# Tile 14 in halves, an earlier compaction, later orders and clock fillers in a graph layer with neighbour quantiles

## Chip, cores and metric

The kernel runs on one core of a Trainium2 chip. The metric is the device time of one execution in microseconds, and the median of several executions counts. One of them is profiled.

## What is computed

`x` holds 2048 rows of 128 floats and `adj` is a 2048 × 2048 matrix of integers with about four nonzeros in a row. Each row keeps some of its neighbours (all but every m-th), and for each feature the three quartiles among the kept neighbours are averaged. The result is mixed with the row's own features, multiplied by a 128 × 128 weight, and added to `b` and to `x`:

```python
mask = A != 0
rank = jnp.cumsum(mask.astype(jnp.int32), axis=1) - 1
num_nbr = mask.sum(axis=1)
m_i = jnp.where(num_nbr > T, jnp.ceil(num_nbr / K).astype(jnp.int32), jnp.int32(1))   # T = 5, K = 2
keep = mask & ~(mask & ((rank + 1) % m_i[:, None] == 0))
n_keep = keep.sum(axis=1)
svals = jnp.sort(jnp.where(keep[:, :, None], x[None, :, :], big), axis=1)
for q in (0.25, 0.5, 0.75):
    idx = jnp.maximum(jnp.ceil(q * n_keep).astype(jnp.int32) - 1, 0)
    agg = agg + w_q * jnp.take_along_axis(svals, idx[:, None, None], axis=1)[:, 0, :]
agg = jnp.where((n_keep > 0)[:, None], agg, 0)
out = (0.5 * agg + 0.5 * x) @ W.T + b + x
```

With few neighbours, m is 1 and nothing is kept. So only rows with six or more neighbours need a gather, and all other rows are a plain product, called the base.

## The kernel before

The order of everything is written out by hand, one list of instructions per engine, with semaphores between them. Each engine works its list strictly in order.

**Tiles.** The adjacency is read in 16 tiles of 128 rows, 1 MB each, by DMAs that SP queues far ahead into a ring of eight buffers (`A`). Tile 15, the last, is read in two halves of 1024 columns. For each tile, ScalarE makes a mask of zeros and ones and counts the nonzeros (`mask`, `cnt`, L544; the second half of tile 15 at L554 with `cntr`). TensorE folds the mask into 512 codes per row (`ps_code`, L730 and L732), and VectorE finds the highest codes with MAX8 (`search`, L858). `keys` turns codes into records (`masked`, `rec`), and `classify` compares the counts with the limits of four classes of rows: S, M, L and X by rising number of neighbours. From it TensorE computes with `earlier` how many rows of the class stand before each row, and `place` turns that into one-hot columns (`slot`, `hot`). `compact` multiplies one-hots and records, so that the rows that need work stand together in `ps_recA`, `ps_recB` (classes S and M) and `ps_recC` (L and X).

**Batches and phases.** `classify`, `earlier`, `keys` and `place` work on batches of tiles from the table `BATCHES`, the last two being tiles 13 and 14 together and tile 15. S and M rows are compacted in four phases F1 to F4; F4 covers tiles 13 to 15. L and X rows are compacted over all tiles, L in two parts.

**From a phase to its result.** `highest` takes the neighbours' keys of a phase (`tops`), `chosen_from` spreads them on TensorE, and `neighbours` turns them into indices (`nb`, `nbL`, `nbX`). POOL gathers the rows of `x` by indirect DMAs (`gather_m`, `gather_s`, `gather_l`, L445), TensorE transposes them (`turned`, into `ps_t`), ScalarE copies them scaled to `pM`, `pS`, `pL`, `pX` (`picked`), and VectorE's sorting networks (`net_m`, `net_s`, `net_l`, `net_x`) make the quartiles in `work`. TensorE multiplies with the weights (`summed`, L719), ScalarE copies to `y` (`finished`), and POOL adds the rows to the output by an indirect DMA (L483), once for each of five ends: E1, E2, E3, E_L and E4. The first such scatter waits until the base is stored.

**The base.** After the last compaction TensorE transposes `x` (`base_turn`), ScalarE copies it (`base_turned`), TensorE multiplies (`base_make`), ScalarE copies the result (`base_made`) and SP stores it. Fillers are products of zeros that nothing reads (`keep_busy`, L737, two after the codes of tiles 4 to 13). At the end, VectorE's `left_over` finds rows that fitted nowhere; they would be computed one by one.

## Time and profile before

| | us |
|---|---|
| median of 3 runs (lowest, highest) | 81.8 (81.62, 82.48) |
| the profiled execution's own time | 82.58 |
| its span in the trace | 80.7 |
| busy: TensorE, VectorE, ScalarE, POOL | 49.5, 46.7, 45.4, 42.3 |
| data moved by DMA | 20.72 MB, 257 GB/s in the mean |

The span runs from the first to the last instruction of the profiled execution; 1.9 us of its own time lie around it. No engine is busy for more than 61% of the span, so busy shares alone don't tell what bounds it. The order of waits does.

### The profile page before, as it was taken

The page shows a single profiled execution, that of the slowest core. Times are in us where ns is not written, and L with a number is a line of the kernel's source. Part 1 is how long each engine was busy: PE and PEld are TensorE (multiplying, and loading weights), DVE is VectorE, ACT ScalarE, POOL GpSimd, SP SyncE. Part 2 cuts the span into 40 slices and gives each one's busy share as a digit, 9 for nine tenths or more (in the row PEclk, how much of TensorE's full clock was granted, in tenths as well). Part 3 has the DMA queues.
Part 4 walks back from the last instruction along what each step waited for, and adds up shares of the span by engine and source line. Part 5 has one row for each costly group of instructions (what it writes and reads, how often), then busy time and mean ns, then how long its engine had stood idle before and what let it go on. Part 6 is the DMA issues. An engine that isn't in the chain of part 4 may idle for free.

```text
span 80.7 us, 1273 instructions
## 1 busy us (share of the span) xinstructions
PE 49.5 (61%) x367; PEld 29.6 (37%) x367; DVE 46.7 (58%) x233; ACT 45.4 (56%) x75; POOL 42.3 (52%) x55
## 2 busy tenths in 40 slices
PE   0050980999768797839676769569993951555000
PEld 0020220445422354424343423448982940533000
DVE  3000044099673397763699287978999599992000
ACT  6609639777897758098859396146676541013000
POOL 6997630000028682008777428780887788835700
PEclk9999999659999999999999999999999999755555
DMA  0899999999999999999999994111185613331020
GB/s 16 289 398 389 408 447 406 443 414 435 414 431 406 431 388 357 401 408 422 422 376 364 368 379 157 49 47 33 53 245 144 182 39 25 30 30 10 4 18 0
DMA packets 7321, 20.72 MB, mean 257 GB/s; under 512 B 1314, under 2 KB 4338, under 8 KB 5394
## 3 DMA queue, kind: packets, MB, share of 16 engines
q1 hardware_dynamic: 5666, 19.18, 60.7%
q0 software_dynamic: 1648, 1.46, 8.6%
q8 instruction: 3, 0.05, 0.3%
q14 instruction: 4, 0.03, 0.1%
HBM read 19.63 MB, written 1.38 MB: 260 GB/s over the span
## 4 chain that ended last, share of the span: by engine, by line
DMA 46%; DVE 15%; PE 13%; issue 8%; SPq 6%; ACT 3%; POOL 2%; POOLq 1%
DMA A<-adj_dram 46%; SPq L383 3%; PE ps_recA L686 2%; PE ps_recB L686 2%; DVE codes L858 2%; PE ps_recA L719 2%; POOL out_dram L483 2%; PE ps_t L696 1%; PE ps_code L730 1%; PE ps_code L675 1%; DVE small L1029 1%; DVE large L1031 1%; PE ps_misc L609 1%; ACT diagw L577 1%; DVE hot L898 1%
## 5 line engine op out<-in xcount | busy, mean ns | idle before, releaser
L544 ACT ACTIVATE mask<-A 128x2048 f16<-128x2048 uint32 (+1 forms) x16 | 29.7, 1855 | 12.7 <-DMA A<-adj_dram 12.7
L445 POOL DMA_INDIRECT g<-x_dram,nb x19 | 20.9, 1100 | 25.7 <-issue 17.3
L730 PE MATMUL ps_code<-mask,diags 128*128 128x512 f16 x64 | 18.9, 421 | 10.8 <-ACT mask L544 10.7
L858 DVE MAX8 codes<-ps_code 128x8 int16<-128x128 f32 x64 | 14.2, 285 | 17.6 <-PE ps_code L732 17.5
L730 PEld LDWEIGHTS ps_code<-mask,diags 128*128 128x128 f16 x64 | 5.3, 103 | 19.8 <-ACT mask L544 14.8
L483 POOL DMA_INDIRECT out_dram<-y,endrow x5 | 8.0, 1592 | 3.4 <-ACT y L537 1.7
L732 PE MATMUL ps_code<-groups,hc 128*128 128x512 f16 x16 | 6.6, 411 | 0.0
L737 PE MATMUL ps_t<-zeros,hc 128*128 128x512 f16 x20 | 5.9, 379 | 0.0
L445 POOL DMA_INDIRECT gL<-x_dram,nbL x3 | 3.0, 997 | 2.6 <-DVE nbL L906 2.0
L719 PE MATMUL ps_recB<-wT,work 128*128 128x128 f32 x12 | 2.5, 359 | 2.5 <-issue 2.5
L696 PE MATMUL ps_t<-ident,g 126*128 126x126 f32 (+1 forms) x19 | 3.3, 279 | 1.0 <-DMA g<-x_dram,nb 1.0
L898 DVE TENSOR_SCALAR hot<-hc,slot 128x200 f16<-128x200 f16 x16 | 3.7, 275 | 0.3
L719 PE MATMUL ps_recA<-wT,work 128*128 128x128 f32 x18 | 3.3, 331 | 1.0 <-DVE work L1004 1.0
L609 PEld LDWEIGHTS ps_misc<-ge,ones 128*128 128x128 f16 x41 | 2.6, 100 | 2.7 <-issue 1.9
L521 ACT ACTIVATE pM<-ps_t 128x378 f32<-128x378 f32 (+1 forms) x4 | 1.9, 464 | 2.7 <-PE ps_t L696 2.7
L719 PEld LDWEIGHTS ps_recA<-wT,work 128*128 128x128 f32 x18 | 2.9, 236 | 1.3 <-DVE work L1004 1.3
L605 PE MATMUL ps_misc<-zeros,hc 128*128 128x512 f16 x1 | 0.6, 585 | 4.1 <-ACT ntri L506 4.1
L719 PEld LDWEIGHTS ps_recB<-wT,work 128*128 128x128 f32 x12 | 2.1, 259 | 2.7 <-issue 2.7
L544 ACT ACTIVATION_READ_ACCUMULATOR mask<-A 128x1 f32 x16 | 3.0, 186 | 0.0
L609 PE MATMUL ps_misc<-ge,ones 128*128 128x4 f16 (+14 forms) x41 | 2.8, 168 | 0.2
L537 ACT COPY y<-ps_recB 128x128 f32<-128x128 f32 x2 | 0.5, 267 | 4.2 <-PE ps_recB L719 4.2
L510 ACT COPY xT<-ps_code 128x512 f32<-128x512 f32 x4 | 2.2, 593 | 1.2 <-PE ps_code L675 1.2
(162 smaller groups left out, 104.5 us busy)
## 6 DMA issues: line engine op xcount, KB each, us to landing
A<-adj_dram SPq DMA_DIRECT2D x15, 1024.0 KB, 17.9
A<-adj_dram SPq DMA_DIRECT2D x2, 512.0 KB, 21.0
out_dram<-base SPq DMA_DIRECT2D x4, 256.0 KB
g<-x_dram,nb POOLq DMA_INDIRECT x19, 5.8
hc<-hconst_dram SPq DMA_DIRECT2D x1, 166.5 KB, 5.9
out_dram<-y,endrow POOLq DMA_INDIRECT x5, 3.2
hc<-hconst_dram SPq DMA_DIRECT2D x1, 66.0 KB, 1.9
wsb<-w_dram SPq DMA_DIRECT2D x1, 64.0 KB, 6.7
```

The source lines that it names most:

```text
L445: G.indirect_dma_start(to, None, x[:, :], bass.IndirectOffsetOnAxis(ap=index.bitcast(U32), axis=0), bounds_check=N - 1, oob_is_err=False). ...
L483: G.indirect_dma_start(out[:, :], bass.IndirectOffsetOnAxis(ap=endrow[:, e:e + 1].bitcast(U32), axis=0), y[:, e, :], None, bounds_check=N ...
L544: nc.scalar.activation(mask[:, t % MASKS, 0:w], A[:, t % RING, 0:w].bitcast(U32), ACT.Sign, accum_out=cnt[:, t:t + 1]).then_inc(s_mask, 1)
L609: return pe.matmul(to, left, right, start=False, stop=True, skip_group_check=True)
L686: last = pe.matmul(to[:, j * D:(j + 1) * D], xT[:, (4 * k + j) * P:(4 * k + j + 1) * P], wTi[:], start=False, stop=True, skip_group_check= ...
L696: last = pe.transpose(ps_t[:, i % 2, j * rows:(j + 1) * rows], u, ident[0:rows, 0:rows])
L719: last = pe.matmul(finish[e % 2], work[:, PARTS * e + k, :], wT[:], start=(k == 0), stop=(k == PARTS - 1))
L730: pe.matmul(ps_code[:, t % 2, :], diags[:, q, :], mask[:, t % MASKS, q * GROUPS:(q + 1) * GROUPS], start=(q == 0), stop=False)
L732: pe.matmul(ps_code[:, t % 2, :], ID, groups[:], start=False, stop=True).then_inc(s_code, 1)
L737: pe.matmul(ps_t[:, bank, :], ID, zeros[:], start=True, stop=True, skip_group_check=True)
L858: last = V.max(codes[:, t, 8 * q:8 * q + 8], ps_code[:, t % 2, q * GQ:(q + 1) * GQ])
L898: V.tensor_scalar(hot[:, t, c:], hc[:, H_SLOT + c:H_MASK], slot[:, t:t + 1], None, ALU.is_equal).then_inc(s_hot, 1)
```

## The change

Five things change.

1. Tile 14 is read and masked in two halves too (`HALVED = 14`), and `cntr` has a column for each of tiles 14 and 15. TensorE waits for the second half ahead of its third product, and `classify` adds the two counts for each batch that ends with tile 14 or 15.
2. `keys` has its own table `KEYED`: tile 13 alone, then tiles 14 and 15 together. `compact` waits for the records tile by tile.
3. TensorE compacts tile 12 ahead of the codes of tile 13. VectorE does `net_s(0)` and `classify(7)` earlier, and `classify(8)` ahead of `place(7)`.
4. In the late part, F4's `highest` and `neighbours` go ahead of the second part of L, and POOL sends F4's M gathers ahead of the last L and X gathers. TensorE's and ScalarE's orders change with that: the `diagw` copies stand ahead of the base, the product that reads them behind the sums, and `turned(7)` (the X rows) between the sums of E1 and E2.
5. TensorE runs 8 products of zeros ahead of E_L's sum and 3 ahead of E4's (`keep_clock`).

```diff
+KEYED = BATCHES[:7] + ((13, 14), (14, 16))
+HALVED = 14
...
-                if t == NT - 1:
+                if t >= HALVED:
                     sp.dma_start(A[:, t % RING, 0:HALF], adj[t * P:(t + 1) * P, 0:HALF]).then_inc(s_adj[t], 16)
-                    sp.dma_start(A[:, t % RING, HALF:], adj[t * P:(t + 1) * P, HALF:]).then_inc(s_rest, 16)
+                    sp.dma_start(A[:, t % RING, HALF:], adj[t * P:(t + 1) * P, HALF:]).then_inc(s_rest[t - HALVED], 16)
...
             gather_s(F3)
+            pool.wait_ge(s_nb[F4], 1)
+            gather_m(F4)
             gather_l(1)
             pool.wait_ge(s_nbX, 1)
             gather(gX[0:XP, :], nbX[0:XP, :], s_gX)
-            pool.wait_ge(s_nb[F4], 1)
-            gather_m(F4)
             gather_s(F4)
...
-                w = HALF if t == NT - 1 else N
+                w = HALF if t >= HALVED else N
...
+                if t >= HALVED:
+                    act.wait_ge(s_rest[t - HALVED], 16)
+                    nc.scalar.activation(mask[:, t % MASKS, HALF:], A[:, t % RING, HALF:].bitcast(U32), ACT.Sign,
+                                         accum_out=cntr[:, t - HALVED:t - HALVED + 1]).then_inc(s_maskr, 1)
...
-                pe.wait_ge(s_rec, i + 1)
...
                     pe.wait_ge(s_hot, t + 1)
+                    pe.wait_ge(s_rec, sum(t >= z for _, z in KEYED) + 1)
...
+            def keep_clock(n):
+
+                pe.wait_ge(s_btc, NT // 4)
+                for _ in range(n):
+                    pe.matmul(ps_code[:, 0, :], ID, zeros[:], start=True, stop=True, skip_group_check=True)
+
             for t in range(NT):
+                if t == 13:
+                    compact(6)
                 pe.wait_ge(s_mask, t + 1)
...
-                    if t == NT - 1 and q == BITS // 2:
-                        pe.wait_ge(s_maskr, 1)
+                    if t >= HALVED and q == BITS // 2:
+                        pe.wait_ge(s_maskr, t - HALVED + 1)
...
             base_turn(0)
+            chosen_from(F4)
             base_turn(1)
-            chosen_from(F4)
+            pe.wait_ge(s_nb[F4], 1)
             l_from(1)
...
             turned(9, *s_units(F4), P)
+            keep_clock(8)
             pe.wait_ge(s_aggL, 1)
             pe.wait_ge(s_aggX, 1)
             summed(E_L)
-            pe.wait_ge(s_aggM, 2)
+            keep_clock(3)
+            pe.wait_ge(s_aggM, AGG_M + 1)
             pe.wait_ge(s_aggS, 3)
             summed(E4)
...
+            net_s(0, pS1[:], [E1])
             highest(F3)
             neighbours(F3)
+            classify(7)
             search(13)
-            net_s(0, pS1[:], [E1])
-            classify(7)
+            keys(7)
             search(14)
-            keys(7)
+            classify(8)
             place(7)
-            classify(8)
             search(15)
             keys(8)
             place(8)
+            highest(F4)
             dve.wait_ge(s_putL, 2)
             highest_l(LX_ROWS)
-            highest(F4)
+            neighbours(F4)
             second_l(LX_ROWS)
```

VectorE from the search of tile 13 to that of tile 15, before (`codes` is a search, `ge` a `classify`, `slot` and `hot` a `place`):

```order
L858 MAX codes<-ps_code 128x8 x4
L959 TENSOR_TENSOR highs<-pS 128x2x64
L960 TENSOR_TENSOR work<-pS 128x2x64
L962 TENSOR_TENSOR work<-highs 128x64
L870 TENSOR_TENSOR ge<-cnt,cc 128x5x2
L858 MAX codes<-ps_code 128x8 x4
L884 TENSOR_TENSOR masked<-codes,hc 128x256
L887 TENSOR_TENSOR rec<-masked,hc 128x2x128
L895 TENSOR_REDUCE slot<-ps_misc 128x2
L898 TENSOR_SCALAR hot<-hc,slot 128x200 x2
L868 TENSOR_TENSOR cnt<-cnt,cntr 128x1
L870 TENSOR_TENSOR ge<-cnt,cc 128x5
```

and now, from the `classify` of tiles 13 and 14 on:

```order
L881 TENSOR_TENSOR cnt<-cnt,cntr 128x1
L884 TENSOR_TENSOR ge<-cnt,cc 128x5x2
L871 MAX codes<-ps_code 128x8 x4
L898 TENSOR_TENSOR masked<-codes,hc 128x128
L901 TENSOR_TENSOR rec<-masked,hc 128x128
L871 MAX codes<-ps_code 128x8 x4
L881 TENSOR_TENSOR cnt<-cnt,cntr 128x1
L884 TENSOR_TENSOR ge<-cnt,cc 128x5
L909 TENSOR_REDUCE slot<-ps_misc 128x2
L912 TENSOR_SCALAR hot<-hc,slot 128x200 x2
L871 MAX codes<-ps_code 128x8 x4
```

The `classify` of tiles 13 and 14 moved ahead of both searches, the network out of this stretch, and the keys of tile 14 behind the last search.

POOL's gathers, before and then now (`g` of 126 rows are M gathers, of 128 rows S gathers; the first two rows are F3's):

```order
L445 DMA g<-x_dram,nb 126x128 x3
L445 DMA g<-x_dram,nb 128x128 x2
L445 DMA gL<-x_dram,nbL 128x128
L445 DMA gX<-x_dram,nbX 126x128
L445 DMA g<-x_dram,nb 126x128 x2
L445 DMA g<-x_dram,nb 128x128 x2
```

```order
L448 DMA g<-x_dram,nb 126x128 x3
L448 DMA g<-x_dram,nb 128x128 x2
L448 DMA g<-x_dram,nb 126x128 x2
L448 DMA gL<-x_dram,nbL 128x128
L448 DMA gX<-x_dram,nbX 126x128
L448 DMA g<-x_dram,nb 128x128 x2
```

The L and X gathers moved behind F4's two M gathers.

TensorE's end, from the transposes of the L picks to the product of E4, now:

```order
L699 MATMUL ps_t<-ident,gL 128x128 x3
L722 MATMUL ps_recA<-wT,work 128x128 x3
L699 MATMUL ps_t<-ident,gX 128x126
L722 MATMUL ps_recB<-wT,work 128x128 x3
L722 MATMUL ps_recA<-wT,work 128x128 x3
L612 MATMUL ps_misc<-diagw,ones 128x27
L699 MATMUL ps_t<-ident,g 128x126 x2
L699 MATMUL ps_t<-ident,g 128x128 x2
L730 MATMUL ps_code<-zeros,hc 128x512 x8
L722 MATMUL ps_recB<-wT,work 128x128 x3
L730 MATMUL ps_code<-zeros,hc 128x512 x3
L722 MATMUL ps_recA<-wT,work 128x128 x3
```

Before, the `diagw` row stood ahead of the first of these, the `gX` row was the second, and the two rows of zeros were not there.

## Rows read from the trace of the kernel before

**Rows 1.** The page: engines and granted clock in 40 slices, and the chain's lines

```profile
PE   0050980999768797839676769569993951555000
...
PEclk9999999659999999999999999999999999755555
...
DMA A<-adj_dram 46%; SPq L383 3%; PE ps_recA L686 2%; PE ps_recB L686 2%; DVE codes L858 2%; PE ps_recA L719 2%; POOL out_dram L483 2%; PE ps_t L696 1%; PE ps_code L730 1%; PE ps_code L675 1%; DVE small L1029 1%; DVE large L1031 1%; PE ps_misc L609 1%; ACT diagw L577 1%; DVE hot L898 1%
```

**Rows 2.** ScalarE in order of time: start, us, instruction, [idle before, what ended it]

```profile
42.31 1.91 ACT L544 ACTIVATE mask<-A 128x2048 f16<-128x2048 uint32 x1 [0.89 <-DMA A<-adj_dram]
...
45.60 1.91 ACT L544 ACTIVATE mask<-A 128x2048 f16<-128x2048 uint32 x1 [1.29 <-DMA A<-adj_dram]
47.42 0.19 ACT L544 ACTIVATION_READ_ACCUMULATOR mask<-A 128x1 f32 x1
...
48.55 1.05 ACT L554 ACTIVATE mask<-A 128x1024 f16<-128x1024 uint32 x1
49.51 0.19 ACT L554 ACTIVATION_READ_ACCUMULATOR mask<-A 128x1 f32 x1
```

**Rows 3.** SP's issues of tile 15's halves, and their times to landing

```profile
26.65 0.33 SPq L380 DMA_DIRECT2D A<-adj_dram  x1
27.02 0.43 SPq L381 DMA_DIRECT2D A<-adj_dram  x1
...
DMA to landing us min/median/max: 20.4/20.4/20.4
...
DMA to landing us min/median/max: 21.5/21.5/21.5
```

**Rows 4.** VectorE in order of time, tile 12's one-hot and the last search

```profile
44.30 0.27 DVE L898 TENSOR_SCALAR hot<-hc,slot 128x200 f16<-128x200 f16 x1
...
51.26 0.89 DVE L858 MAX8 codes<-ps_code 128x8 int16<-128x128 f32 x4
```

**Rows 5.** TensorE in order of time, codes of tile 13 and 15

```profile
44.37 1.04 PE L730 MATMUL ps_code<-mask,diags 128*128 128x512 f16 x4 [0.79 <-ACT mask L544]
...
50.19 0.38 PE L732 MATMUL ps_code<-groups,hc 128*128 128x512 f16 x1
```

**Rows 6.** VectorE in order of time, from the last compaction to the last network

```profile
53.54 0.30 DVE L926 MAX8 tl<-ps_recC 73x8 f32<-73x128 f32 x1 [0.48 <-PE ps_recC L644]
...
55.38 0.17 DVE L906 TENSOR_REDUCE nbL<-prodL 128x1 int32<-128x17 f32 x1
...
56.82 0.74 DVE L992 TENSOR_TENSOR work<-pM 128x567 f32<-128x567 f32 x1
...
63.71 0.36 DVE L1008 TENSOR_TENSOR lt<-pL 128x192 f32<-128x192 f32 x1 [0.95 <-ACT pL L521]
...
71.70 0.23 DVE L962 TENSOR_TENSOR work<-highs 128x64 f32<-128x64 f32 x1
```

**Rows 7.** POOL in order of time, two gathers and the last scatter; all scatters together

```profile
56.34 0.99 POOL L445 DMA_INDIRECT gL<-x_dram,nbL  x1 [1.98 <-DVE nbL L906]
57.63 1.54 POOL L445 DMA_INDIRECT gX<-x_dram,nbX  x1 [0.30 <-issue]
...
74.73 1.55 POOL L483 DMA_INDIRECT out_dram<-y,endrow  x1 [1.06 <-ACT fbn L596]
...
L483 POOL DMA_INDIRECT out_dram<-y,endrow x5 | 8.0, 1592 | 3.4 <-ACT y L537 1.7
```

**Rows 8.** TensorE in order of time, the products of E1, E_L and E4

```profile
63.10 0.83 PE L719 MATMUL ps_recA<-wT,work 128*128 128x128 f32 x6
...
69.42 1.62 PE L719 MATMUL ps_recB<-wT,work 128*128 128x128 f32 x6 [2.52 <-issue]
72.03 1.62 PE L719 MATMUL ps_recA<-wT,work 128*128 128x128 f32 x6 [0.99 <-DVE work L1004]
```

**Rows 9.** DMA issues at 56 to 58 us: KB each, us to landing

```profile
gL<-x_dram,nbL POOLq DMA_INDIRECT x1, 2.5
...
gX<-x_dram,nbX POOLq DMA_INDIRECT x1, 3.8
```

More of the change, by code:

```diff
@@ L179, in build @@
         cnt = sb("cnt", [P, NT], F32)
-        cntr = sb("cntr", [P, 1], F32)
+        cntr = sb("cntr", [P, NT - HALVED], F32)
         ge = sb("ge", [P, 5, NT], F16)
@@ L297, in build @@
         s_x = sem("s_x")
-        s_rest = sem("s_rest")
+        s_rest = [sem(f"s_rest{t}") for t in range(HALVED, NT)]
         s_mask = sem("s_mask")
@@ L368, in build @@
         PICKED_M, PICKED_S, PICKED_L, PICKED_X = (5, 9), (2, 6, 10), 7, 8
+        AGG_M = 1
         FILLS = len(g) + len(gL) + 4
@@ L401, in _ @@
                 sp.wait_ge(s_mask, NT)
-                sp.wait_ge(s_maskr, 1)
+                sp.wait_ge(s_maskr, NT - HALVED)
                 sp.wait_ge(s_list, 16 * NT)
@@ L552, in _ @@
                     picked_s(1, pS1[:, :, 0, :], F1)
-            act.wait_ge(s_rest, 16)
-            nc.scalar.activation(mask[:, t % MASKS, HALF:], A[:, t % RING, HALF:].bitcast(U32), ACT.Sign,
-                                 accum_out=cntr[:]).then_inc(s_maskr, 1)
             act.wait_ge(s_top[F3], 1)
@@ L567, in _ @@
             end_row(E_L, recL[:, KEYS:FIELDS])
-            base_made(0)
-            base_made(1)
-            base_turned(2)
-            base_turned(3)
-            picked_s(5, pS23[:, :, 1, :], F3)
-            base_made(2)
-            base_made(3)
             act.wait_ge(s_wcol, 1)
@@ L579, in _ @@
             last.then_inc(s_dw, 1)
+            base_made(0)
+            base_turned(2)
+            base_made(1)
+            base_turned(3)
+            picked_s(5, pS23[:, :, 1, :], F3)
+            base_made(2)
+            base_made(3)
             picked(6, pL[:], sum(LU), LR, LW)
+            finished(E1)
             act.wait_ge(s_gt, 8)
@@ L585, in _ @@
             last.then_inc(s_pk, 1)
-            finished(E1)
             finished(E2)
@@ L774, in _ @@
                 if t == 13:
-                    compact(6)
                     chosen_from(F3)
@@ L795, in _ @@
             base_make(0)
+            base_turn(2)
             pe.wait_ge(s_row, 2)
@@ L798, in _ @@
             base_make(1)
-            base_turn(2)
             base_turn(3)
+            base_make(2)
             turned(5, *s_units(F3), P)
-            base_make(2)
             base_make(3)
-            pe.wait_ge(s_nb[F4], 1)
+            turned(6, *both(l_units(0), l_units(1)), P)
+            pe.wait_ge(s_bc, 4)
+            pe.wait_ge(s_aggM, AGG_M)
+            pe.wait_ge(s_aggS, 2)
+            summed(E1)
+            turned(7, [s_gX], [gX[0:XP, :]], XP)
+            summed(E2)
+            summed(E3)
+            pe.wait_ge(s_nbX, 1)
             pe.wait_ge(s_dw, 1)
             misc(xweight, ones[0:LX_ROWS, :], diagw[0:LX_ROWS]).then_inc(s_xw, 1)
-            turned(6, *both(l_units(0), l_units(1)), P)
-            turned(7, [s_gX], [gX[0:XP, :]], XP)
-            pe.wait_ge(s_bc, 4)
-            pe.wait_ge(s_aggM, 1)
-            pe.wait_ge(s_aggS, 2)
-            summed(E1)
-            summed(E2)
-            summed(E3)
             turned(8, *m_units(F4), MP)
             turned(9, *s_units(F4), P)
+            keep_clock(8)
             pe.wait_ge(s_aggL, 1)
@@ L865, in classify @@
                 dve.wait_ge(s_mask, hi)
-                if hi == NT:
-                    dve.wait_ge(s_maskr, 1)
-                    step(V.tensor_tensor(cnt[:, NT - 1:NT], cnt[:, NT - 1:NT], cntr[:], ALU.add))
+                if hi > HALVED:
+                    dve.wait_ge(s_maskr, hi - HALVED)
+                    step(V.tensor_tensor(cnt[:, hi - 1:hi], cnt[:, hi - 1:hi],
+                                         cntr[:, hi - HALVED - 1:hi - HALVED], ALU.add))
                     settle()
@@ L873, in keys @@
             def keys(i):
-                lo, hi = BATCHES[i]
+                lo, hi = KEYED[i]
                 r = slice(lo, hi)
@@ L1131, in _ @@
             chosen(prodX[x], exX[x], selX[x, 1], nbX[x], s_nbX)
-            neighbours(F4)
             net_m(0, pM123[:], [E1, E2, E3])
```

## The prediction

> **What bounds the kernel now.** I read the chain of work that ended last, and then each engine in order of time from 42 us on. The reader is to see three stretches in it. The adjacency stream sets the end of the first: the chain gives 46% of the span to it [rows 1], and the last half of tile 15 was issued at 27.02 and took 21.5, so it landed at 48.5, where ScalarE starts on it (48.55) [rows 2, 3]. The second stretch, 48.5 to 53.5, is a relay from ScalarE over TensorE to VectorE: masks, codes, keys, one-hots, compaction. Here VectorE runs without idle time: the code of tile 15 is ready at 50.57 (50.19 + 0.38), but VectorE starts its search only at 51.26, after the keys, one-hots and counts of the tiles before [rows 4, 5]. The third stretch, 53.5 to 72, is VectorE again. It is busy from 53.54 on, has one wait of 0.95 us (at 63.71, for the L picks pL) and ends its last network at 71.70 + 0.23 = 71.93 [rows 6]. Then come the product of the last end E4 at 72.03, a copy, a POOL scatter at 74.73 and a tail of 6.0 us to the span's end at 80.7 [rows 7, 8]. TensorE is no bound for most of this, but its granted clock is at the lower of its two levels (1.2 GHz) from about 69.4, in the last slices [rows 1]: the product of E1, three matmuls in six passes, took 0.83 us at full clock, that of E4 1.62 [rows 8].
>
> **The stream and tile 14 in halves.** The bytes are the same, and the last half of tile 15 still lands at 48.5. This I cost at nothing; the bounds are −0.1 and +0.4, one DMA instruction of 0.43 us more on SP's queue [rows 3], covered by some 20 us of transfers that stand ahead of it. The halves of tile 15 landed at 26.65 + 20.4 = 47.05 and 48.5: 1.47 us for 512 KB, against 3.28 for the whole tile 14 (ScalarE's start on tile 13 at 42.31, next row 45.60) [rows 2, 3]. So a half costs no more than its share. The Trainium skill's "DMA: Bandwidth & Descriptors", section "Bandwidth", says to batch to at least 1 MiB for 75% of the peak. By that the two halves would be slower than one tile; the trace disagrees where the pieces queue behind each other, 357 GB/s for the half against 320 for the whole.
>
> With halves, the first of tile 14 should land about 1.5 us before 45.58, at 44.1, while ScalarE finishes tile 13 at 44.3. ScalarE then takes half one in 1.15 us (1.04 plus the accumulator's read), idles, and takes half two at 45.60 to 46.75. Tile 14 is ready at 46.75 instead of 47.61, and tile 15 as before at 49.70 [rows 2].
>
> **Compaction of tile 12 first.** TensorE did the codes of tile 13 at 44.37 [rows 5]; now it waits for tile 12's one-hot (44.30 + 0.27 = 44.57) [rows 4], compacts, and starts them near 44.8, 0.4 us later. That is covered: VectorE does the three instructions of net_s(0) in this place, and its next search is not before 47.1 anyway, since classify(7) stands ahead of it and waits for 46.75. In return phase F3's neighbours are ready 0.3 us earlier, which POOL gains in its queue but nobody waits for.
>
> **VectorE from 47 to 53.** By the durations of before: the search of tile 13 at 47.15, its keys to 48.55, the search of 14 at 48.58 (code 14 ready near 47.75), ending 49.46. Then a wait until 49.72 for tile 15's count, two small steps to 50.10, slot and two one-hots to 50.70. The search of 15 starts at 50.62 instead of 51.26: 0.64 earlier, of which the two keys instructions, over two tiles instead of one, give back some 0.14. TensorE now compacts tile 14 also behind this last keys step, 0.1 us that lie under the last one-hot. **Step 1: −0.50**, bounds −0.15 (half one late, so that classify(7) waits until 47.6 as now) and −0.60. The time at which VectorE finds the last compaction done goes from 53.54 to 53.04 [rows 4, 6].
>
> **From the tops to the networks.** The same instructions stand here, only neighbours(F4) comes first; net_m started 3.28 us after the compaction [rows 6] and will again, at 56.3. TensorE waits for nb4 before l_from(1), and its base stage waits behind that. But nb4 is due at 54.25 and l_from needs topX, due at 54.6, in any case, so this wait costs nothing, with bounds of −0.2 and +0.2. The next thing due for net_m, F3's M picks, is ready near 55.8.
>
> **Gathers.** nb4 moves from just ahead of net_m (56.82) to 54.25, and POOL sends F4's two M gathers ahead of the last L gather. POOL starts some 0.8 us after the index (nbL ended 55.38 + 0.17 = 55.55, its gather started 56.34) [rows 6, 7]. So: M at 55.05 and 56.35, L at 57.85, X at 59.65, and the two S until 63.7, with the 0.99 to 1.54 us that POOL took for each and 0.3 between them [rows 7]. Who pays is L: issued 1.5 us later than before (56.34). There it took 2.5 us to land, and the X gather 3.8, beside the base stores [rows 9]; so L lands at 60.4 to 61.7. TensorE's base stage, earlier by what topX is earlier, ends near 60.6, and the diagw product, which stood ahead of the L picks and waited for ScalarE, now stands behind the sums. So pL is ready at 61.7 to 62.7 instead of 63.69. VectorE's net_s(1), 0.5 earlier, ends at 62.2. **Step 2: of the wait of 0.95, 0.75 goes**, bounds −0.95 and 0. The X gather, 2 us later, is needed only at 65.3 and due by 64.5.
>
> The Trainium skill's "SBUF — State Buffer", section "Who interferes with whom", says that a VectorE instruction with two SBUF inputs contends with a GpSimd one that reads SBUF. That speaks against gathers beside net_m. The trace shows a gather of 1.54 us beside net_m and of 0.99 right before it [rows 7], so the trace agrees that there is some such price. By the row a gather costs 0.55 more there; without it L would land 0.5 earlier and the wait for pL be gone in full.
>
> **The last products.** VectorE's end, 71.93, becomes 70.7 by steps 1 and 2. turned(9) ended at 66.9 before (69.42 less the idle 2.52) [rows 8] and ends by 65.8 to 66.6 now; eight fillers at full clock cost 0.22 us each (four of 512 columns span 1.04, one alone 0.38, so (1.04 − 0.38)/3 [rows 5]), 1.75 us, and end before the E_L product is due at 68.1. It takes 0.83, three fillers 0.65: done by 69.7, 1 us before E4 is due. So the fillers are hidden. What they should bring: before, TensorE had no work from 66.9 to 69.4 and the clock was at half after it [rows 1, 8]; earlier in the program, with pauses such as 0.79 us [rows 5], it stayed full. With them the longest pause is 1 us, so I take the full clock for both products. **Step 3: −0.79** (1.62 − 0.83) on E4's path, bounds −0.8 and +0.3 (half clock: 1.62 + 3 × 0.43 = 2.9 us for E_L and fillers, where VectorE leaves 72.03 − 69.42 = 2.6). The Trainium skill's "TensorE: Matmul & The Clock Gate", section "What's actually happening", says the throttled state is the default and activity releases it; the trace agrees, 1.62 against 0.83.
>
> **POOL's scatters.** E4's began 1.08 us after its product ended (72.03 + 1.62 = 73.65, 74.73), and with the product ending at 71.5 it is due at 72.6. POOL has four scatters ahead of it, of 1.59 us in the mean and 0.3 between them [rows 7]: from 64.0 on it is done with them at 71.3. No charge, bounds 0 and +0.5.
>
> **Sum.** −0.50 − 0.75 − 0.79 = −2.04, near −2.1 with the 0.05 of smaller shifts that I round in. The profiled execution, 82.58 with a span of 80.7, would be 80.5 with a span of 78.6. It lies 0.8 above the median of the three runs, 81.8; against that the forecast is **79.7**.
>
> **The rivals.** (a) *The L gather is late.* If it lands at 62.7 or later, the wait for pL is as long as before and step 2 is gone: 80.5; for it speaks the contention with the base stores, against it that 3.8 was the longer of the two flights here [rows 9]. (b) *The fillers don't hold the clock* through the wait for E4: step 3 is gone, 80.5, or 80.8 with the 0.3. For it: the row of slices shows half clock in the eighth and ninth slice too (14 to 18 us), behind a slice in which TensorE did nothing [rows 1]. (c) *Tile 14 in halves does nothing*, since both land near 45.6 together: step 1 shrinks to 0.15, 80.1. (d) *Slower.* The clock falls before turned(9), in the wait for the gathers at 61. Then the eight fillers take 3.4 us (twice 0.22 each), E_L 1.62, three more 1.3, and E4 starts 6.3 us after turned(9) ends instead of when its data are ready. It started at 72.03 before; so the point that decides is turned(9) ending at 65.75: from there on nothing is left of the gain. If its gather lands as late as now (66.9), E4 starts at 73.2 and the kernel takes 83.0. Against it: the pauses before it are under 1 us.
>
> **How the numbers follow.** All three steps within their bounds: 0.56, with 79.0 to 80.4. (a) 0.14, (b) 0.14, (c) 0.06, (d) 0.04, and 0.06 for two of (a) to (c) together, 81 to 82. Range 79.0 to 81.4. About 1% (0.8 us) is what a measurement of this kernel tells from no change. Faster by over 1% (below 81.0): the main case, (c), and most of (a) and (b), 0.82. Within 1%: 0.13. Slower: 0.05.
>
> **What would show it.** In the changed profile: ScalarE's second half of tile 14 ends near 46.8 and tile 15's at 49.7; the last search starts at 50.6; the last compaction is seen at 53.0; net_m starts at 56.3; net_l with a wait under 0.4 us; the row of TensorE's clock stays full to the end and both last products take 0.83; the last scatter starts at 72.6. It is wrong if pL comes after 63, if the fillers take 0.42 each, or if the last half of tile 15 lands past 49.

## The result and the profile after

The changed kernel takes 81.19 us in the median of eight runs (80.72 to 83.85), the kernel before 82.23 in eight runs beside them. The ratio is 0.9874 with a 95% interval of 0.9828 to 0.992: 1.04 us faster. The forecast was 79.7, which is 2.1 us less than the 81.8 of the three runs then known. (Medians here and below are over all runs; ratios leave the disturbed runs out, so the two need not agree to the last tenth.)

The page shows the granted clock at half in a place where it was full before, and full where it was at half:

```profile
PE   0050894867778669669578695787996599954000
...
PEclk9999999999999999999999999999999965999755
```

ScalarE in order of time, the second halves of tiles 14 and 15 (answers to [rows 2]; L551 is the line of second halves):

```profile
44.75 1.06 ACT L551 ACTIVATE mask<-A 128x1024 f16<-128x1024 uint32 x1 [0.23 <-DMA A<-adj_dram]
...
47.86 1.06 ACT L551 ACTIVATE mask<-A 128x1024 f16<-128x1024 uint32 x1 [0.28 <-DMA A<-adj_dram]
48.82 0.19 ACT L551 ACTIVATION_READ_ACCUMULATOR mask<-A 128x1 f32 x1
```

The last mask is ready at 49.01, against 49.70 in [rows 2]. Whether the change did this had to be found out, since the whole rest of the kernel hangs on this moment. The profile of before, at 82.58 us, was also slower than its own median. So the marks that follow are counted from the last mask on.

VectorE in order of time (answers to [rows 4, 6]):

```profile
49.11 0.16 DVE L881 TENSOR_TENSOR cnt<-cnt,cntr 128x1 f32<-128x1 f32 x1 [0.47 <-ACT mask L551]
...
49.95 0.89 DVE L871 MAX8 codes<-ps_code 128x8 int16<-128x128 f32 x4
...
52.24 0.30 DVE L924 MAX8 tops<-ps_recB 127x8 f16<-127x128 f32 x1 [0.36 <-PE ps_recB L644]
...
53.26 0.19 DVE L920 TENSOR_REDUCE nb<-prod 128x4 int32<-128x36 f32 x1
...
55.59 0.74 DVE L1006 TENSOR_TENSOR work<-pM 128x567 f32<-128x567 f32 x1
...
61.24 0.29 DVE L976 TENSOR_TENSOR work<-highs 128x128 f32<-128x128 f32 x1
62.38 0.41 DVE L1022 TENSOR_TENSOR lt<-pL 128x192 f32<-128x192 f32 x1 [0.85 <-ACT pL L524]
...
70.41 0.29 DVE L976 TENSOR_TENSOR work<-highs 128x64 f32<-128x64 f32 x1
```

The wait for pL, 0.95 us before, is still 0.85. POOL in order of time, TensorE at the L picks, and the flight of the L gather show why (answers to [rows 7 to 9]):

```profile
52.69 1.01 POOL L448 DMA_INDIRECT g<-x_dram,nb  x1 [0.30 <-issue]
54.31 1.08 POOL L448 DMA_INDIRECT g<-x_dram,nb  x1 [0.62 <-issue]
55.70 1.59 POOL L448 DMA_INDIRECT g<-x_dram,nb  x1 [0.30 <-issue]
57.59 1.34 POOL L448 DMA_INDIRECT gL<-x_dram,nbL  x1 [0.30 <-issue]
...
64.71 1.63 POOL L486 DMA_INDIRECT out_dram<-y,endrow  x1 [1.30 <-ACT y L540]
...
72.79 1.55 POOL L486 DMA_INDIRECT out_dram<-y,endrow  x1 [0.79 <-ACT fbn L599]
```

```profile
60.01 0.38 PE L699 MATMUL ps_t<-ident,gL 128*128 128x128 f32 x2
61.49 0.33 PE L699 MATMUL ps_t<-ident,gL 128*128 128x128 f32 x1 [1.10 <-DMA gL<-x_dram,nbL]
```

```profile
gL<-x_dram,nbL POOLq DMA_INDIRECT x1, 3.9
```

The L gather starts at 57.59, behind the two M gathers, and flies 3.9 us where it flew 2.5. TensorE stands at its transposes from 60.39 to 61.49. Last, TensorE's end and the clock around it (the windows' columns: stretch and length, busy time of TensorE, its weight loads, VectorE, ScalarE, POOL, then the granted clock, share of DMA, GB/s):

```profile
66.31 2.27 PE L730 MATMUL ps_code<-zeros,hc 128*128 128x512 f16 x8
68.42 0.83 PE L722 MATMUL ps_recB<-wT,work 128*128 128x128 f32 x6
...
70.81 0.91 PE L722 MATMUL ps_recA<-wT,work 128*128 128x128 f32 x6 [0.91 <-DVE work L1018]
```

```profile
60.00:61.00 1.00, 0.39 (x4) 0.16 (x2) 0.96 (x4) 0.58 (x1) 0.69 (x2) 1.00 0.21 55
61.00:62.00 1.00, 0.51 (x4) 0.49 (x5) 0.50 (x2) 0.14 (x1) 1.00 (x1) 1.00 1.02 283
62.00:63.00 1.00, 0.58 (x6) 0.39 (x4) 0.62 (x2) 0.61 (x2) 0.69 (x2) 1.00 0.85 240
...
63.50:64.00 0.50, 0.50 (x5) 0.50 (x5) 0.47 (x3) 0.35 (x2) 0.00 (x0) 0.66 0.00 0
64.00:65.00 1.00, 1.00 (x7) 1.00 (x6) 0.93 (x6) 0.27 (x1) 0.29 (x1) 0.50 0.24 66
...
67.00:67.50 0.50, 0.50 (x3) 0.20 (x2) 0.43 (x5) 0.00 (x0) 0.50 (x1) 0.93 0.88 86
```

TensorE was busy for half of the time between 60 and 63, its clock fell to half at 63.7, and it was full again at 67.0, during the fillers. Both last products have the full clock: 0.83 and 0.91 us, against 1.62 in [rows 8].

### The profile page after: what moved, and what is told of

Its sections match the earlier page's. It is cut to its first block, busy times and chain, and to the rows that moved or that the text cites. A ratio compares the mean times of both kernels' runs of the same rounds, so it can differ in the third digit from the quotient of the medians.

```text
span 78.9 us, 1308 instructions
## 1 busy us (share of the span) xinstructions
PE 51.3 (65%) x378; PEld 30.9 (39%) x378; DVE 47.1 (60%) x234; ACT 46.3 (59%) x77; POOL 42.6 (54%) x55
## 3 DMA queue, kind: packets, MB, share of 16 engines
HBM read 19.63 MB, written 1.38 MB: 266 GB/s over the span
## 4 chain that ended last, share of the span: by engine, by line
DMA 45%; issue 15%; DVE 14%; POOL 6%; SPq 5%; PE 4%; ACT 2%; POOLq 1%
DMA A<-adj_dram 40%; POOL g L448 5%; DMA gL<-x_dram,nbL 5%; PE ps_code L741 2%; SPq L386 2%; POOL out_dram L486 1%; DVE codes L871 1%; DVE small L1043 1%; DVE large L1045 1%; SPq L389 1%; POOLq L493 1%; ACT pL L524 1%; PE ps_code L743 1%; ACT mask L547 1%; SPq L388 1%
## 5 line engine op out<-in xcount | busy, mean ns | idle before, releaser
L547 ACT ACTIVATE mask<-A 128x2048 f16<-128x2048 uint32 (+1 forms) x16 | 28.8, 1802 | 10.8 <-DMA A<-adj_dram 10.7
L741 PE MATMUL ps_code<-mask,diags 128*128 128x512 f16 x64 | 18.4, 412 | 10.4 <-ACT mask L547 9.6
L730 PE MATMUL ps_code<-zeros,hc 128*128 128x512 f16 x11 | 3.1, 418 | 0.0
L647 PE MATMUL ps_recC<-rec,hot 128*73 128x129 f16 x16 | 2.9, 220 | 0.0
L540 ACT COPY y<-ps_recA 128x128 f32<-128x128 f32 x3 | 0.8, 265 | 3.5 <-PE ps_recA L722 3.5
```

The costliest lines, as they stand in the source:

```text
L547: nc.scalar.activation(mask[:, t % MASKS, 0:w], A[:, t % RING, 0:w].bitcast(U32), ACT.Sign, accum_out=cnt[:, t:t + 1]).then_inc(s_mask, 1)
L730: pe.matmul(ps_code[:, 0, :], ID, zeros[:], start=True, stop=True, skip_group_check=True)
L741: pe.matmul(ps_code[:, t % 2, :], diags[:, q, :], mask[:, t % MASKS, q * GROUPS:(q + 1) * GROUPS], start=(q == 0), stop=False)
```

## The experiments

All marks in the table are microseconds behind the moment at which the last mask was ready, in each kernel's profile: the last search, net_m, the end of net_s(1), the wait for pL, the end of the last network, the fifth scatter, the span's end.

| kernel | mask at | search | net_m | net_s(1) ends | wait pL | networks end | scatter 5 | span ends |
|---|---|---|---|---|---|---|---|---|
| before | 49.70 | 1.56 | 7.12 | 13.06 | 0.95 | 22.23 | 25.03 | 31.00 |
| before_again | 49.14 | 1.57 | 7.12 | 13.05 | 0.96 | 22.28 | 25.08 | 30.86 |
| changed | 49.01 | 0.94 | 6.58 | 12.52 | 0.85 | 21.69 | 23.78 | 29.89 |
| after_again | 49.47 | 0.94 | 7.15 | 13.08 | 1.21 | 22.53 | 24.62 | 30.73 |
| e1_gathers_back | 49.16 | 0.94 | 6.57 | 12.51 | 0 | 20.67 | 23.21 | 29.14 |
| e2_no_fillers | 49.43 | 0.94 | 6.58 | 12.52 | 0.99 | 21.79 | 24.59 | 30.67 |
| e3_tile14_whole | 49.20 | 0.98 | 6.62 | 12.55 | 1.41 | 22.24 | 24.33 | 30.10 |
| e4_compact12_back | 50.16 | 0.94 | 6.57 | 12.50 | 0.53 | 21.31 | 23.42 | 29.84 |
| e5_early_part_back | 49.17 | 1.54 | 7.17 | 13.11 | 1.26 | 22.64 | 24.72 | 30.63 |
| e6_late_orders_back | 49.27 | 0.99 | 6.80 | 12.73 | 1.11 | 22.14 | 24.23 | 30.43 |
| e7_base_by_group | 49.40 | 0.97 | 6.80 | 12.73 | 0 | 20.90 | 22.98 | 29.20 |
| e8_three_fillers | 50.37 | 0.94 | 6.58 | 12.52 | 0.80 | 21.64 | 24.44 | 30.43 |
| e9_group_tile14_whole | 49.30 | 1.00 | 6.82 | 12.76 | 0 | 20.92 | 23.01 | 28.90 |
| e10_diagw_alone | 49.39 | 0.94 | 6.65 | 12.58 | 0 | 20.75 | 22.83 | 29.01 |

### Both kernels once more

No edit.

> The changed kernel once more, as the base line of this set and for a second profile. In its first profile the last mask of tile 15 was ready at 49.01, in that of the kernel before at 49.70, though both end with the same stream. Theory P (the stream's end varies from run to run, and the change itself is worth about 1.0 us): the time from the last mask to the span's end is again about 29.9, as in the first profile, against 31.0 of the kernel before, while the mask's own time moves by some tenths. Theory Q (the halves of tile 14 end the stream earlier): the last mask is again ready near 49.0. Ratio to the kernel before 0.983 to 0.992 in both.

> The kernel before once more, for a second profile. In the first one the last mask was ready at 49.70; in nine profiles of changed kernels it was ready between 49.01 and 50.16. Theory P (the stream's end varies from run to run whatever the kernel): it lies in that range or up to 50.5, and all later marks stand as far behind it as in the first profile: the last search 1.56, net_m 7.1, the fifth scatter 25.0, the span's end 31.0 us. Theory Q (the kernel before ends its stream later by its nature): it is at 49.7 or later.

The changed kernel had 81.74 us in the median of six, ratio 0.9828 (0.9759 to 0.9896). Its second profile had the last mask at 49.47 and the span's end 30.73 behind it, where Theory P expected 29.9. TensorE's five transposes and VectorE's net_m in it:

```profile
50.77 1.24 PE L699 MATMUL ps_t<-ident,g 126*128 126x126 f32 x5
...
56.62 0.74 DVE L1006 TENSOR_TENSOR work<-pM 128x567 f32<-128x567 f32 x1
```

The granted clock of TensorE was at half from 50.8 to 54.3 in this profile. The transposes took 1.24 us where they took 0.73 in the first profile, and net_m came 0.57 later behind the last mask, although the last search stood at the same 0.94. The L gather then flew 4.2 us instead of 3.9, and the wait for pL was 1.21. So one kernel's marks can differ by 0.8 us, and a mark behind a stretch at half clock says nothing of an edit.

The kernel before had 82.03 in one run and every mark up to the fifth scatter within 0.05 us of its first profile, but its last mask at 49.14:

```profile
48.96 0.18 ACT L554 ACTIVATION_READ_ACCUMULATOR mask<-A 128x1 f32 x1
...
74.22 1.55 POOL L483 DMA_INDIRECT out_dram<-y,endrow  x1 [1.06 <-ACT fbn L596]
```

Theory Q falls: neither kernel keeps its own end of the stream. Theory P holds for the stream, whose end moves by over a microsecond from run to run (49.01 to 50.37 in the table), and for the marks of the kernel before; for those of the changed kernel it holds only up to the last search. Nothing here ties the 0.69 us between the two first profiles to the change.

### POOL's gathers in the old order

```diff
-            pool.wait_ge(s_nb[F4], 1)
-            gather_m(F4)
             gather_l(1)
             pool.wait_ge(s_nbX, 1)
             gather(gX[0:XP, :], nbX[0:XP, :], s_gX)
+            pool.wait_ge(s_nb[F4], 1)
+            gather_m(F4)
```

> One part undone: POOL sends the last L gather and the X gather ahead of F4's M gathers, as before. In the changed kernel VectorE still waits 0.85 us for pL, and the L gather starts at 57.59, behind two M gathers, and lands at 61.4. Theory A (the M gathers ahead hold the L picks up): the L gather starts near 55.5, lands near 58, and the wait for pL is gone, so net_l starts 0.8 us earlier and the kernel is 0.7 to 0.9 us faster than the changed one. Theory B (TensorE's base stage or ScalarE holds the L picks up anyway): the wait stays within 0.2 us and the time is the same. Theory C (the M gathers, then 2 us later, are late for net_m of F4, due at 67): a wait of some tenths comes there and half of the gain is lost.

80.65 us in the median, ratio 0.9828 (0.9768 to 0.9887). VectorE's net_l and POOL's gather and last scatters:

```profile
61.59 0.35 DVE L1022 TENSOR_TENSOR lt<-pL 128x192 f32<-128x192 f32 x1
...
55.58 1.00 POOL L448 DMA_INDIRECT gL<-x_dram,nbL  x1 [1.95 <-DVE nbL L920]
...
70.51 1.56 POOL L486 DMA_INDIRECT out_dram<-y,endrow  x1 [0.31 <-issue]
72.37 1.56 POOL L486 DMA_INDIRECT out_dram<-y,endrow  x1 [0.30 <-issue]
```

Theory A by the marks: the wait is gone, the networks end 1.02 us earlier and the span 0.75. The times alone don't show it, as the ratio is the same 0.9828 as that of the changed kernel in this set; but three more kernels with POOL's gathers in this order, further below, have 0.9736 to 0.9765. B falls, and so does C, as nothing waits for the M gathers. But the fifth scatter comes only 0.57 earlier, for now it starts 0.30 behind the fourth: POOL's own row of scatters has become the bound, with the first one at 64.76.

### No fillers, and three of them

```diff
-            keep_clock(8)
...
-            keep_clock(3)
```

> One part undone: both runs of fillers (8 and 3 products of zeros) are left out. In the changed kernel the granted clock fell to half near 63.7 and was full again from 67.0, in the middle of the eight fillers, and the product of E4 took 0.91 us. Theory D (the fillers bring the clock back in time for E4): without them it stays at half, E4's product takes 1.6 us and the kernel is 0.6 to 0.8 us slower than the changed one. Theory E (the sums and transposes ahead of them bring it back alone): within 0.2 us of the changed one.

81.55 us, ratio 0.9895 (0.9851 to 0.9938), 0.0067 or 0.55 us above the changed kernel of the same set, though the two intervals overlap. In the marks the span ends 0.78 us later. TensorE's wait for the L gather, and its last product:

```profile
62.05 0.33 PE L699 MATMUL ps_t<-ident,gL 128*128 128x128 f32 x1 [1.25 <-DMA gL<-x_dram,nbL]
...
64.41 0.83 PE L722 MATMUL ps_recA<-wT,work 128*128 128x128 f32 x6
...
71.32 1.62 PE L722 MATMUL ps_recA<-wT,work 128*128 128x128 f32 x6 [1.76 <-DVE work L1016]
```

Theory D in its price: 1.62 us instead of 0.91. Its picture, that the fillers bring a lost clock back, fits the first profile of the changed kernel alone. Here TensorE waited longer for the L gather (1.25 us against 1.10), yet the product at 64.41 still ran at full clock. In the nine other profiles with both rows of fillers the clock was full when the eight began (they took 1.89 us, not 2.27), so there they kept it. In all ten E4's product took 0.91. With only the first of the two edits, the three fillers left:

> The changed kernel with the three fillers ahead of E4 alone; the eight ahead of E_L are left out. Theory T (the eight do the work, since without them TensorE has nothing to do for 2.9 us ahead of E_L's product): the clock falls as without fillers, three products of zeros are too few to bring it back, E4's product takes 1.6 us, and the time is that without any fillers, ratio near 0.990. Theory U (the three are enough): E4's product takes 0.9 us and the time is that of the changed kernel, 0.983 to 0.987.

81.89 us, ratio 0.9887 (0.9847 to 0.9927), close to that of no fillers at all, and E4's product again took 1.62:

```profile
70.19 0.89 PE L730 MATMUL ps_code<-zeros,hc 128*128 128x512 f16 x3
72.11 1.62 PE L722 MATMUL ps_recA<-wT,work 128*128 128x128 f32 x6 [1.03 <-DVE work L1017]
```

Theory U falls by this row: the three alone are not enough, and the eight are needed. The interval of the ratio also holds the 0.987 of Theory U, so the ratio doesn't decide. Whether the eight would do without the three was not run.

### Tile 14 whole

```diff
-HALVED = 14
+HALVED = 15
```

> One part undone: tile 14 is read and masked whole (only tile 15 in halves), all orders stay. Theory F (the halves bring tile 14's mask 0.9 us earlier, and the last search with it): classify(7) waits until 47.6, the last search starts 0.3 to 0.5 us later behind the last mask, and the kernel is 0.3 to 0.5 us slower than the changed one. Theory G (POOL's row of gathers, which runs without a pause from F3's first gather at 47.1 to the L gather, decides when the L picks come, so the halves are worth nothing by themselves): the same time within 0.2 us, because the wait for pL shrinks by what the rest is later.

81.3 us, ratio 0.9828 (0.976 to 0.9896), equal to the changed kernel's in this set. VectorE's count of tile 15 and last search, and ScalarE's last mask:

```profile
49.36 0.14 DVE L881 TENSOR_TENSOR cnt<-cnt,cntr 128x1 f32<-128x1 f32 x1
...
50.18 0.89 DVE L871 MAX8 codes<-ps_code 128x8 int16<-128x128 f32 x4
...
49.01 0.19 ACT L551 ACTIVATION_READ_ACCUMULATOR mask<-A 128x1 f32 x1
```

The time is what theory G says, but not by its reason: the last search stands 0.98 behind the last mask, against 0.94, so the halves don't bring it forward at all. In the changed kernel VectorE is early and waits 0.47 us at the count of tile 15; with tile 14 whole it gets there just in time. Of the 0.56 us more of wait for pL (1.41), 0.5 is the flight of the L gather, 4.4 us instead of 3.9; it moved between 3.5 and 4.4 in the seven profiles with this order of gathers. To be free of that, the fastest kernel was run with tile 14 whole, too (below).

### The early part and the compaction

Part 1 to 3 of the change undone (`HALVED = 15`, `KEYED = BATCHES`, `compact(6)` behind the codes, and VectorE's order):

```diff
-            net_s(0, pS1[:], [E1])
             highest(F3)
             neighbours(F3)
-            classify(7)
             search(13)
-            keys(7)
+            net_s(0, pS1[:], [E1])
+            classify(7)
             search(14)
-            classify(8)
+            keys(7)
             place(7)
+            classify(8)
             search(15)
```

> Parts 1 to 3 of the change undone together (tile 14 whole, keys by the old batches, tile 12 compacted behind the codes of tile 13, VectorE's order from the search of tile 13 to that of tile 15 as before); the late orders and the fillers stay. Theory H (step 1 of the prediction, by VectorE's order): the last search starts 1.5 to 1.6 us after the last mask is ready instead of 0.94, everything behind it is 0.5 to 0.6 us later, ratio to the kernel before near 0.994. Theory I (the early part is worth nothing, because POOL's row decides when the L picks come): the same as the changed kernel, 0.987. The wait for pL tells them apart as well: 0.8 to 1.2 us by H, under 0.5 by I.

81.74 us, ratio 0.9896 (0.9854 to 0.9938).

```profile
50.71 0.88 DVE L870 MAX8 codes<-ps_code 128x8 int16<-128x128 f32 x4
...
63.54 0.36 DVE L1021 TENSOR_TENSOR lt<-pL 128x192 f32<-128x192 f32 x1 [1.26 <-ACT pL L524]
```

The last search stands 1.54 behind the last mask instead of 0.94, and net_m 0.59 later: theory H, by the marks. The ratio lies between those that H and I named, 0.994 and 0.987, and doesn't decide. The wait for pL is 1.26, so it didn't absorb the loss: F4's indices are later by the same amount, and the L gather behind them. Only the compaction undone:

```diff
             for t in range(NT):
-                if t == 13:
-                    compact(6)
...
                 if t == 13:
+                    compact(6)
                     chosen_from(F3)
```

> One part undone: TensorE compacts tile 12 behind the codes of tile 13 again. Both the prediction and the theory of POOL's row say nearly nothing: F3's neighbours come 0.3 to 0.6 us later, and F3's five gathers with them, but POOL is done with them before F4's indices are ready, or nearly (in the changed kernel POOL ended F3's gathers at 53.70, F4's indices were ready at 53.45). So 0 to +0.3 us against the changed kernel. If the compaction ahead of the codes matters by another way (the search of tile 13 kept waiting), it is slower by over 0.4 us.

81.25 us, ratio 0.9844 (0.9785 to 0.9902), and every mark up to net_s(1) within 0.02 us: nothing. The shorter wait for pL, 0.53, goes with the shortest flight of the L gather in this order, 3.5 us.

### The late orders, and of them the two diagw moves alone

> Part 4 of the change undone alone (POOL's, TensorE's, ScalarE's and VectorE's orders behind the last compaction as before); the early part and the fillers stay. Theory J (the late orders bring nothing, since F4's M gathers only take the place that the L gather had): the time is within 0.3 us of the changed kernel, with a wait for pL of 0.8 to 1.0 us. Theory K (the prediction's step 2): 0.7 us slower than the changed kernel. A third way: faster than the changed one by up to 0.3 us, if the L gather, 2 us earlier, lets the L picks come when TensorE's base stage ends.

81.32 us, ratio 0.9863 (0.9816 to 0.991). TensorE's diagw product and VectorE's net_l:

```profile
61.76 0.17 PE L612 MATMUL ps_misc<-diagw,ones 73*128 73x27 f16 x1 [1.35 <-ACT diagw L580]
...
63.12 0.36 DVE L1021 TENSOR_TENSOR lt<-pL 128x192 f32<-128x192 f32 x1 [1.11 <-ACT pL L524]
```

Theory J: within the measurement the late orders brought nothing. In the marks the wait is 0.26 longer without them. net_m is 0.22 later, but that isn't the orders' doing: the one-hot of tile 15 took 0.47 us in this profile instead of 0.27, and it did so, with net_m at the same 6.80, in e7_base_by_group, where F4's neighbours stand ahead.

```profile
52.01 0.47 DVE L914 TENSOR_SCALAR hot<-hc,slot 128x200 f16<-128x200 f16 x1
```

The row of the diagw product names the old cause of the wait: TensorE stood 1.35 us at it, ahead of the L picks, while the L gather had landed at 58.6 (55.59 and 3.0 of flight). ScalarE made the diagw copies only at 60.93, behind the base's. So two moves were made alone on top, ScalarE's copies ahead of the base's and TensorE's product behind the sums:

```diff
             end_row(E_L, recL[:, KEYS:FIELDS])
+            act.wait_ge(s_wcol, 1)
+            for i in range(3):
+                last = nc.scalar.activation(diagw[0:LX_ROWS, i, :], ID[0:LX_ROWS, CAP_L:LX_ROWS], ACT.Copy,
+                                            scale=wcol[0:LX_ROWS, i:i + 1])
+            last.then_inc(s_dw, 1)
             base_made(0)
...
             base_made(3)
-            act.wait_ge(s_wcol, 1)
-            for i in range(3):
-                last = nc.scalar.activation(diagw[0:LX_ROWS, i, :], ID[0:LX_ROWS, CAP_L:LX_ROWS], ACT.Copy,
-                                            scale=wcol[0:LX_ROWS, i:i + 1])
-            last.then_inc(s_dw, 1)
             picked(6, pL[:], sum(LU), LR, LW)
...
             base_make(3)
-            pe.wait_ge(s_nb[F4], 1)
-            pe.wait_ge(s_dw, 1)
-            misc(xweight, ones[0:LX_ROWS, :], diagw[0:LX_ROWS]).then_inc(s_xw, 1)
...
             summed(E3)
+            pe.wait_ge(s_nb[F4], 1)
+            pe.wait_ge(s_dw, 1)
+            misc(xweight, ones[0:LX_ROWS, :], diagw[0:LX_ROWS]).then_inc(s_xw, 1)
```

> The kernel with all late orders undone, and of these one made again: ScalarE's three diagw copies stand ahead of the base's copies, and TensorE's product of them behind the sums of E1 to E3; POOL's gathers stay in the old order. With all late orders undone TensorE waited 1.35 us for the diagw copies ahead of the transposes of the L picks, and VectorE 1.11 us for pL. Theory W (the diagw product ahead of the L picks was the whole of the old wait): the wait for pL is gone, under 0.2 us, and the time is 0.4 to 0.9 us below that with all late orders undone (ratio 0.986), near that of the gathers in the old order alone (80.65 median). Theory Y (F4's earlier neighbours or the moved base steps are needed too): a wait of 0.5 us or more remains.

```profile
61.89 0.35 DVE L1021 TENSOR_TENSOR lt<-pL 128x192 f32<-128x192 f32 x1
```

Theory W: no wait is left, and the two moves suffice; which of the two is needed was not run. Ratio 0.9736 (0.9681 to 0.9792). Three of the six runs took 79.98 to 80.24 and three 82.07 to 82.19, with a median of 81.15; the ratio stands on the first three. What made the others long stays open.

### The base by quarters

```diff
-                sp.dma_start(out_t[g], base[:, 4 * g:4 * g + 4, :]).then_inc(s_bst, 16)
+                sp.dma_start(out_t[g], base[:, 4 * g:4 * g + 4, :]).then_inc(s_bst[g], 16)
...
-            pool.wait_ge(s_bst, 64)
             for e in ends:
+                for k in {E1: (0,), E2: (1, 2), E3: (3,)}.get(e, ()):
+                    pool.wait_ge(s_bst[k], 16)
```

> The kernel with POOL's gathers in the old order, and one edit more: each quarter of the base has its own semaphore, and the scatters of E1, E2 and E3 wait for the quarters that hold their rows, not for the whole base. With the gathers in the old order alone POOL's five scatters ran in a row from 64.76, each 0.3 us behind the last, so that E4's started at 72.37 although its product had ended at 70.8. Theory R (the first scatter waits for the last store of the base, and the row of scatters is then the bound): the first scatter starts near 64.2, right behind the last gather, E4's near 71.9, and the kernel is 0.3 to 0.5 us faster than with the gathers alone (80.65 median there), near 80.2. Theory S (the first scatter waits for something else, E1's copy or POOL itself): it starts at 64.7 again, and the time is the same.

80.38 us, ratio 0.9751 (0.9702 to 0.98).

```profile
64.64 1.68 POOL L488 DMA_INDIRECT out_dram<-y,endrow  x1 [0.30 <-issue]
...
72.38 1.55 POOL L488 DMA_INDIRECT out_dram<-y,endrow  x1 [0.43 <-ACT fbn L601]
```

Theory R in its mechanism: the first scatter stands 0.30 behind the last gather, and the fifth is no longer 0.30 behind the fourth. Behind the last mask the fifth is 0.23 earlier. The gain in the median, 0.27, is less than two sets of runs can tell apart. With tile 14 whole on top:

> The fastest kernel so far (gathers in the old order, a semaphore for each quarter of the base), with tile 14 whole. There VectorE doesn't wait for the L picks, so what the halves bring or cost must show in full. Theory V (the halves bring nothing, since the count of tile 15 gates VectorE at the last mask either way): the last search starts 0.94 to 1.0 us behind the last mask in both, and the times agree within 0.2 us. Theory F (they bring tile 14 early and the rest with it): 0.3 us slower or more.

80.13 us, ratio 0.9765 (0.9723 to 0.9807): theory V, the marks agree within 0.03 us up to the fifth scatter. The medians are 0.25 apart, the ratios 0.12 us the other way. The kernel with the two diagw moves has its fifth scatter at 22.83 with the base whole, so that order comes as far without the quarters. e7_base_by_group and e9_group_tile14_whole are the fastest whose runs all agree, each 2.1 us in the median below the kernel before of its set (82.5 and 82.27).

## Why the prediction was wrong

The time, 81.19, lies within the range, but the gain is 1.04 us where 2.1 was forecast (2.04 by the three steps). By the marks of the two first profiles, counted from the last mask, it came like this:

| step | forecast | measured | from |
|---|---|---|---|
| 1, VectorE's early order | −0.50 | −0.54 | net_m, 7.12 to 6.58 |
| 2, the wait for pL | −0.75 | −0.10 | 0.95 to 0.85 |
| the networks behind it | 0 | +0.10 | 8.22 to 8.32 |
| 3, the clock at E4 | −0.79 | −0.71 | product's start to copy, 1.65 to 0.94 |
| tail behind the fifth scatter | 0 | +0.14 | 5.97 to 6.11 |

The sum of the measured steps is −1.11, as the span's marks show (31.00 to 29.89), and agrees with the 1.04 of the runs. The tail's 0.14 is less than the two profiles of the kernel before differ in it (5.97 and 5.78), so it tells nothing. The table stands on one profile of each kernel; the second one of the changed kernel, with its stretch at half clock, ends 0.84 us later.

**Step 2 is the step that failed**, as a term of the sum: "of the wait of 0.95, 0.75 goes". 0.10 of it went. The mechanism was in the text, and rival (a), the late L gather, is nearly what happened: counted from the last mask at 49.70, as the prediction did, it landed at 62.18 where (a) said 62.7, and pL came at 63.07, past the 63 that was named as a sign of being wrong. Two sizes were off. I took 1.0 and 1.2 us for POOL's two M gathers, where the second took 1.59 beside net_m; I had that price in view, in the X gather's 1.54, but put it on the wrong gathers. And the flight was 3.9 us, just past the end of my range of 2.5 to 3.8. From F4's indices to pL it took 8.9 us, and from them to the end of net_s(1) 8.1. Both hang on VectorE in the same way, so no earlier stream or order would have helped. That is what the set of early parts shows: with them undone the L gather started 4.1 us behind F4's indices as before, and the wait did not shrink (1.26, with a longer flight).

I also took the late orders for one thing. They hold a pair of moves that removes the old wait (the diagw copies ahead of the base and their product behind the sums, shown without the other late orders) and one that puts a new wait of nearly equal size in its place (F4's M gathers ahead of the L gather, shown by undoing it). From the end of net_s(1) to the networks' end, the first was worth 1.24 us (9.41 to 8.17), and the second cost 1.01 (8.16 to 9.17).

**Step 1** was right in size and partly wrong in reason. The order and grouping of VectorE's work did all of it. The halves of tile 14 did none. Rival (c), by which step 1 would shrink to 0.15 if they did nothing, had its price wrong, as with tile 14 whole the last search still stood at 0.98: VectorE has to wait for tile 15's count anyway, so it had 0.47 us to spare. The compaction of tile 12 was worth nothing, as said. The halves cost nothing, also as said.

**Step 3** was right in size, but not in its picture. I expected the clock to stay full; in the first profile it fell at 63.7 and was back at 67.0, during the eight fillers. They took 2.27 us instead of 1.75, so that E_L's product started at 68.42, behind its data at 68.04; E4's was not held up, as TensorE still waited 0.91 us for its data. Why the clock fell there is open. The late gathers alone don't explain it: with no fillers, with tile 14 whole and in the second profile of the changed kernel TensorE waited longer for the L gather (1.25, 1.57 and 1.38 us against 1.10), and the clock stayed full for at least five microseconds more. In rival (d), eight fillers at twice 0.22 us are 3.5 us and not 3.4, which moves its sum by 0.1.

**The starting point** was off as well: 81.8 was the median of three runs, and eight gave 82.23.

## What to carry to other kernels

Where the same list of edits removes a wait and reorders a queue in front of the same datum, price the datum's whole path from its index to its use, and set it against the path of the one who waits. If both start at the same event, making that event earlier changes nothing. When a transfer's end varies by a microsecond from run to run, compare two profiles by marks behind that end, and look at the granted clock and the length of each instruction before a difference is put down to an edit: the marks of the kernel before repeated within 0.05 us, those of the changed kernel moved by 0.57 with a stretch at half clock. And before splitting a transfer, ask whether its reader would have to wait for the next one anyway.

## What the runs showed of the hardware

- The L gather, an indirect one, flew 2.5 to 3.0 us when it was issued before the first of the base's stores (at 55.5 to 56.3), and 3.5 to 4.4 when it was issued among them (57.6 to 59.0), in seven profiles each. That the stores are the reason was argued from this order in time, not isolated.
- The clock fell at 63.7 in the first profile of the changed kernel, where TensorE had been busy for 1.5 of the three microseconds from 60 to 63. With tile 14 whole it had been busy for 1.4 of the same three, and the clock stayed full. In the kernel before it had done nothing for 2.5 us ahead of the fall at 69.4.
- A gather took POOL 1.59 us beside net_m's first instructions, which have two inputs in SBUF, and 1.08 just before (55.70 and 54.31 in the rows above). The Trainium skill's "SBUF — State Buffer", section "Who interferes with whom", names the contention of such instructions with GpSimd's reads, but infers that they don't hold up the writing of descriptors. These two rows speak for a price of 0.5 us on an indirect gather.
- E4's product took 0.91 us in all ten profiles with eight products of zeros ahead of E_L's product and three ahead of E4's, and 1.62 in the four without the eight, of which one had the three.
